# Down-weight quantization moved to the last stage, and weight sums kept per tile

### What is the reference?

```python
x = x + attn(layernorm(x), Wq, Wk, Wv, Wo)   # 16 heads, T 4096, D 2048
x = x + ffn(layernorm(x), w_gate, w_up, w_down)

def _quant_weight(w):
    scale = jnp.mean(jnp.abs(w)) + EPS
    return jnp.clip(jnp.round(w / scale), -1.0, 1.0), scale
def _quant_act(x):
    s = jnp.max(jnp.abs(x), axis=-1, keepdims=True) / 127.0 + EPS
    return jnp.clip(jnp.round(x / s), -128.0, 127.0), s
def _qlinear(x, w):
    wq, ws = _quant_weight(w); xq, xs = _quant_act(x)
    return jnp.einsum('bsi,oi->bso', xq, wq) * xs * ws
def ffn(x, w_gate, w_up, w_down):            # H 2048, I 8192
    return _qlinear(silu(_qlinear(x, w_gate)) * _qlinear(x, w_up), w_down)
```

### What was edited?

In attention and in gate and up, each magnitude sum now goes to a column of its own in `wacc` (192 columns); VectorE no longer adds it to a running total. The final scale is formed by a tree of adds over 64 columns, a transpose, and a tree in two parts (sum and rounding error) over 128 values; it runs three times. The quantization jobs of the down weight leave `_phase_C2` and stand in `_phase_C3`: 8 between the activation tiles of the first half (one before every eighth), 56 between its output blocks, four to a block. Each works in two halves of 1024 columns, with sign and magnitude on ScalarE and three thresholds on VectorE: where the largest intermediate value of a 128-channel group lies in a band (`M16`), the weight near the threshold is the mean of its two possible values. `_phase_C2` has a row maximum (`reduce_max`) per tile for that. The buffer of quantized weights is single where it was double.

```diff
-        kb.do("vector", lambda e: e.memset(wacc[:, 0:3], 0.0))
...
-                kb.wait("sync", S["wabf"], max(0, S["wabf"].v - 1))
-                src = wg_t[o] if mat == "g" else wu_t[o]
-                kb.dma("sync", wab[:, slot, :], src, S["wab%d" % slot])
+                if len(abs_done) >= 2:
+                    kb.wait("sync", S["wabf"], abs_done[-2])
+                srcw = wg_t[o] if mat == "g" else wu_t[o]
+                kb.dma("sync", wab[:, slot, :], srcw, S["wab%d" % slot])
                 kb.wait("scalar", S["wab%d" % slot])
-                kb.wait("scalar", S["wabf"], S["wabf"].v)
-                kb.do("scalar", lambda e, slot=slot: e.activation(
+                col = o if mat == "g" else 64 + o
+                kb.do("scalar", lambda e, slot=slot, col=col: e.activation(
                     wab[:, slot, :], wab[:, slot, :], AF.Abs,
-                    accum_out=wacc[:, 6:7]), inc=S["sq"])
-                ai = 0 if mat == "g" else 1
-                kb.wait("vector", S["sq"])
-                kb.do("vector", lambda e, ai=ai: e.tensor_add(
-                    wacc[:, ai:ai + 1], wacc[:, ai:ai + 1], wacc[:, 6:7]),
-                    inc=S["wabf"])
+                    accum_out=wacc[:, col:col + 1]), inc=S["wabf"])
+                abs_done.append(S["wabf"].v)
...
         srow = sb(ces, "srow", [1, 512], F32)
         ps_c2 = pst(ces, "ps_c2", [128, 4, 512])
         ps_cx = pst(ces, "ps_cx", [128, 512])
@@ -815,30 +825,114 @@
         kb.do("vector", lambda e: e.memset(M2[:, :, :], 0.0))
         kb.wait("tensor", S["h2q"], h2q_at)
 
-        def plan_ws_final(ai, base):
-            kb.wait("gpsimd", S["wabf"])
-            kb.do("gpsimd", lambda e, ai=ai: e.tensor_reduce(
-                wtot[0:1, ai:ai + 1], wacc[:, ai:ai + 1], AXC, OP.add),
-                inc=S["par"])
-            kb.wait("tensor", S["par"])
+        def plan_ws_final(acol, base, hedged=False):
+            kb.wait("vector", S["wabf"])
+            w = 32
+            while w >= 1:
+                kb.do("vector", lambda e, acol=acol, w=w: e.tensor_add(
+                    wacc[:, acol:acol + w], wacc[:, acol:acol + w],
+                    wacc[:, acol + w:acol + 2 * w]))
+                w //= 2
+            kb.do("vector", lambda e: e.drain(), inc=S["vrow"])
+            kb.wait("tensor", S["vrow"])
...
+            k = 64
+            while k >= 1:
+                x = lambda a, b: srow[0:1, a:b]
+                kb.do("vector", lambda e, k=k: e.tensor_add(
+                    srow[0:1, 256:256 + k], x(0, k), x(k, 2 * k)))
...
+                kb.do("vector", lambda e, k=k: e.tensor_copy(
+                    x(0, k), srow[0:1, 256:256 + k]))
+                k //= 2
+            kb.do("vector", lambda e: e.tensor_add(
+                srow[0:1, 0:1], srow[0:1, 0:1], srow[0:1, 128:129]))
...
-        wd_jobs += [("q", o2, q) for o2 in range(16) for q in range(4)]
...
+                col = 128 + 4 * o2 + q
+                kb.do("scalar", lambda e, col=col: e.activation(
                     wdab[:, :], wdab[:, :], AF.Abs,
-                    accum_out=wacc[:, 6:7]), inc=S["sq"])
-                kb.wait("vector", S["sq"])
-                kb.do("vector", lambda e: e.tensor_add(
-                    wacc[:, 2:3], wacc[:, 2:3], wacc[:, 6:7]),
-                    inc=S["wabf"])
+                    accum_out=wacc[:, col:col + 1]), inc=S["wabf"])
             elif job[0] == "fin":
-                plan_ws_final(2, 8)
-            else:
-                _, o2, q = job
-                kb.wait("sync", S["wabf"], S["wabf"].v)
-                kb.wait("sync", S["wdqd"], evb.get("wdq", 0))
-                kb.dma("sync", wdab[:, :],
-                       wd_t[o2][:, 16 * q:16 * q + 16, :], S["wab0"])
-                kb.wait("vector", S["wab0"])
-                kb.wait("vector", S["abs"], 3)
-                kb.do("vector", lambda e: e.tensor_single_scalar(
-                    g1w[:, :], wdab[:, :], wscol[:, 9:10], OP.is_ge))
-                kb.do("vector", lambda e: e.scalar_tensor_tensor(
-                    wdqs[:, :], wdab[:, :], wscol[:, 10:11], g1w[:, :],
-                    OP.is_le, OP.subtract), inc=S["wdq"])
-                kb.do("vector", lambda e: e.drain(), inc=S["wabf"])
-                kb.wait("sync", S["wdq"])
-                kb.dma("sync", wdq_sp[o2][:, 2048 * q:2048 * q + 2048],
-                       wdqs[:, :], S["wdqd"])
-                evb["wdq"] = S["wdqd"].v
+                plan_ws_final(128, 8, hedged=True)
...
+                    M2[:, st, :], M2[:, st, :], gabs[:, sp_, :]))
+                if st == 0:
+                    kb.do("vector", lambda e, o=o, sp_=sp_: e.reduce_max(
+                        gmax[:, o:o + 1], gabs[:, sp_, :], AX),
+                        inc=S["gu"])
+                else:
+                    kb.do("vector", lambda e, sp_=sp_: e.reduce_max(
+                        tcol[:, :], gabs[:, sp_, :], AX))
+                    kb.do("vector", lambda e, o=o: e.tensor_max(
+                        gmax[:, o:o + 1], gmax[:, o:o + 1], tcol[:, :]),
+                        inc=S["gu"])
                 evb[("ga", sp_)] = S["gu"].v
...
-        kb.settle([S["gud0"], S["gud1"], S["wdqd"]])
+        kb.settle([S["gud0"], S["gud1"]])
+        kb.do("vector", lambda e: e.tensor_single_scalar(
+            wacc[:, 0:64], gmax[:, :], wscol[:, 8:9], OP.mult))
+        kb.do("vector", lambda e: e.tensor_single_scalar(
+            wacc[:, 64:128], wacc[:, 0:64], HEDGE_LO, OP.is_ge))
+        kb.do("vector", lambda e: e.tensor_single_scalar(
+            M16[:, :], wacc[:, 0:64], HEDGE_HI, OP.is_le))
+        kb.do("vector", lambda e: e.tensor_mul(
+            M16[:, :], M16[:, :], wacc[:, 64:128]), inc=S["gmx"])
...
-        wdqb = sb(ces, "wdqb", [128, 2, 8192], BF16)
+        wdqb = sb(ces, "wdqb", [128, 8192], BF16)
...
+        wdw = sb(ces, "wdw", [128, 2048], F32)
+        sgw = sb(ces, "sgw", [128, 1024], BF16)
+        p0t = sb(ces, "p0t", [128, 1024], BF16)
+        p1t = sb(ces, "p1t", [128, 1024], BF16)
+        wdq3 = sb(ces, "wdq3", [128, 1024], BF16)
...
+        q3_jobs = [(o2, q) for o2 in range(16) for q in range(4)]
+        q3_idx = [0]
+
+        def plan_wd_q():
+            if q3_idx[0] >= len(q3_jobs):
+                return
+            o2, q = q3_jobs[q3_idx[0]]
+            q3_idx[0] += 1
+            kb.wait("sync", S["wqv"], evb.get("wfree", 0))
+            kb.dma("sync", wdw[:, :],
+                   wd_t[o2][:, 16 * q:16 * q + 16, :], S["wdb0"])
+            for h in range(2):
+                hs = slice(1024 * h, 1024 * h + 1024)
+                kb.wait("scalar", S["wdb0"])
+                kb.wait("scalar", S["wqv"], evb.get("sgread", 0))
+                kb.do("scalar", lambda e, hs=hs: e.activation(
+                    sgw[:, :], wdw[:, hs], AF.Sign, scale=-1.0))
+                kb.do("scalar", lambda e, hs=hs: e.activation(
+                    wdw[:, hs], wdw[:, hs], AF.Abs), inc=S["wqs"])
+                kb.wait("vector", S["wqs"])
+                kb.wait("vector", S["gmx"])
+                kb.wait("vector", S["wdqd"], evb.get("q3spill", 0))
+                kb.do("vector", lambda e, hs=hs: e.tensor_single_scalar(
+                    p0t[:, :], wdw[:, hs], wscol[:, 9:10], OP.is_ge))
+                kb.do("vector", lambda e, hs=hs: e.tensor_single_scalar(
+                    p1t[:, :], wdw[:, hs], wscol[:, 12:13], OP.is_ge))
+                kb.do("vector", lambda e, hs=hs: e.tensor_single_scalar(
+                    wdq3[:, :], wdw[:, hs], wscol[:, 13:14], OP.is_ge),
+                    inc=S["wqv"])
+                evb["wfree"] = S["wqv"].v
+                kb.do("vector", lambda e: e.tensor_add(
+                    p1t[:, :], p1t[:, :], wdq3[:, :]))
+                kb.do("vector", lambda e: e.scalar_tensor_tensor(
+                    p1t[:, :], p1t[:, :], 0.5, p0t[:, :],
+                    OP.mult, OP.subtract))
+                for c in range(8):
+                    co = 16 * q + 8 * h + c
+                    kb.do("vector", lambda e, c=c, co=co:
+                          e.tensor_single_scalar(
+                              p1t[:, 128 * c:128 * c + 128],
+                              p1t[:, 128 * c:128 * c + 128],
+                              M16[:, co:co + 1], OP.mult))
+                kb.do("vector", lambda e: e.tensor_add(
+                    p0t[:, :], p0t[:, :], p1t[:, :]))
+                kb.do("vector", lambda e: e.tensor_mul(
+                    wdq3[:, :], p0t[:, :], sgw[:, :]), inc=S["wqv"])
+                evb["sgread"] = S["wqv"].v
+                kb.wait("sync", S["wqv"])
+                kb.dma("sync",
+                       wdq_sp[o2][:, 2048 * q + 1024 * h:
+                                  2048 * q + 1024 * h + 1024],
+                       wdq3[:, :], S["wdqd"])
+                evb["q3spill"] = S["wdqd"].v
+            if q == 3:
```

(167 more changed lines are left out.)

1 line of the change is left out of this document (removed).

### What did one profiled run look like?

One profiled execution on the slowest core, in us unless ns is written; L12 is line 12 of the kernel. 1 busy time (PEld: TensorE's weight loads), 2 busy tenths in 40 slices (PEclk: granted clock), 3 DMA queues, 4 the chain that ended last, 5 costly groups with the idle time before them and its releaser, 6 DMA issues.

```text
span 15055.1 us, 103590 instructions; the slowest of 8 cores (14898.3 to 15055.1 us)
## 1 busy us (share of the span) xinstructions
PE 6770.7 (45%) x28918; PEld 2906.9 (19%) x28918; DVE 5390.6 (36%) x9002; ACT 2328.0 (15%) x3552; POOL 286.3 (2%) x79
## 2 busy tenths in 40 slices
PE   6579943333333333335411455544444451065057
PEld 3324411111111111112100222221121120032023
DVE  4541122333323332331255222223333337912920
ACT  2320022222222222221011111110000000000000
POOL 0000000000000000000010000000000003000000
PEclk9678865555555555556655767677667665588578
DMA  2211111000010001102201222222222221122122
GB/s 73 82 54 51 47 48 59 30 30 30 30 59 30 30 30 40 54 17 59 69 19 36 84 83 80 75 84 91 85 86 99 84 86 48 60 78 74 60 73 76
DMA packets 207194, 896.49 MB, mean 60 GB/s; under 512 B 23217, under 2 KB 39602, under 8 KB 142130
## 3 DMA queue, kind: packets, MB, share of 16 engines
q1 hardware_dynamic: 197426, 856.28, 16.4%
q0 software_dynamic: 9216, 33.56, 1.3%
HBM read 747.14 MB, written 176.16 MB: 61 GB/s over the span
## 4 chain that ended last, share of the span: by engine, by line
PE 39%; DVE 26%; DMA 14%; ACT 8%; issue 8%; DVEq 2%; SPq 1%; POOLq 1%; ACTq 1%; PEldq 0%; PEld 0%; POOL 0%
PE ps_c L926 7%; DMA wdab<-wd_t 7%; PE ps_a L330 7%; PE ps_c L935 6%; PE ps_c L1065 6%; ACT Psb L564 4%; PE ps_bt L598 4%; PE ps_b L536 3%; PE ps_b L621 2%; DMA wdqb<-wdq_sp 2%; PE ps_a L266 2%; DMA wab<-wg_t 2%; DMA wab<-wu_t 1%; DVE Psb L574 1%; DVE Ssb L550 1%
## 5 line engine op out<-in xcount | busy, mean ns | idle before, releaser
L926 PE MATMUL ps_c<-h2q,wqg 128*128 128x512 bf16 x4096 | 1137.3, 441 | 2245.5 <-DVE wqu L916 2245.5
L1065 PE MATMUL ps_c<-xq,wdqb 128*128 128x512 bf16 x4096 | 953.3, 398 | 1458.8 <-DVE xq L1051 1120.5
L330 PE MATMUL ps_a<-H,wbuf 128*128 128x512 bf16 x4096 | 1002.5, 413 | 41.2 <-issue 24.0
L935 PE MATMUL ps_c<-h2q,wqu 128*128 128x512 bf16 x4096 | 1008.2, 403 | 0.0
L926 PEld LDWEIGHTS ps_c<-h2q,wqg 128*128 128x128 bf16 x4096 | 446.4, 110 | 2904.1 <-issue 2691.8
L581 PE MATMUL ps_bt<-identb,bcols 128*1 128x128 bf16 x256 | 67.8, 265 | 1849.4 <-DVE bcols L576 1849.4
L542 ACT COPY Ssb<-ps_b 128x512 f32<-128x512 f32 x896 | 525.2, 586 | 1952.5 <-PE ps_b L536 1897.8
L1065 PEld LDWEIGHTS ps_c<-xq,wdqb 128*128 128x128 bf16 x4096 | 413.7, 102 | 1999.5 <-issue 1560.6
L598 PE MATMUL ps_bt<-identb,Psb 128*128 128x128 bf16 x4608 | 637.5, 302 | 188.3 <-DVE crow L585 119.3
L536 PE MATMUL ps_b<-kbuf,qbuf 128*128 128x512 bf16 x1152 | 596.6, 556 | 274.7 <-ACT Ssb L542 164.5
L564 ACT ACTIVATE Psb<-Ssb,cols 128x512 bf16<-128x512 f32 (+7 forms) x256 | 566.9, 2214 | 873.3 <-DVE cols L559 873.3
(11 more groups left out here) (153 smaller groups left out, 7432.5 us busy)
## 6 DMA issues: line engine op xcount, KB each, us to landing
wdab<-wd_t SPq DMA_DIRECT2D x128, 1024.0 KB, 7.6
wab<-wg_t SPq DMA_DIRECT2D x64, 1024.0 KB, 5.6
wab<-wu_t SPq DMA_DIRECT2D x64, 1024.0 KB, 5.6
wgb<-wg_t SPq DMA_DIRECT2D x64, 1024.0 KB, 7.1
wub<-wu_t SPq DMA_DIRECT2D x64, 1024.0 KB, 9.2
gu_sp<-gust SPq DMA_DIRECT2D x256, 256.0 KB, 2.4
gub<-gu_sp SPq DMA_DIRECT2D x128, 512.0 KB, 3.6
wdqb<-wdq_sp SPq DMA_DIRECT2D x32, 2048.0 KB, 8.6
```

The lines of the kernel that those rows point to most:

```text
L330: e.matmul(ps_a[:, 4 * g + strip, :], wbuf[:, fs, 128 * i:128 * i + 128], H1[:, i, col:col + 512], start=(i == 0), stop=(i == 15)),
L926: kb.do("tensor", lambda e, i=i, st=st, sp_=sp_: e.matmul(ps_c2[:, sp_, :], wqg[:, 128 * i:128 * i + 128], h2q[:, i, 512 * st:512 * st + 512],
L935: kb.do("tensor", lambda e, i=i, st=st, sp_=sp_: e.matmul(ps_c2[:, 2 + sp_, :], wqu[:, 128 * i:128 * i + 128], h2q[:, i, 512 * st:512 * st ...
L1065: e.matmul(ps_c3[:, sub, :], wdqb[:, osl, 128 * i2:128 * i2 + 128], xq2[:, i2, 512 * sub:512 * sub + 512], start=(i2 == 0), stop=(i2 == 63)),
```

### How fast was the old version?

| | |
|---|---|
| time, median of 2 runs | 15013.88 us (15012.03 to 15015.72) |
| profiled execution: time / span of its slowest core | 15056.67 us / 15055.1 us |
| TensorE matmul / VectorE / ScalarE busy | 6770.7 (45%) / 5390.6 (36%) / 2328.0 us (15%) |
| chain by engine: PE, DVE, DMA, ACT, issue | 39%, 26%, 14%, 8%, 8% |
| gate matmul L926: idle before it, released by VectorE's L916 | 2245.5 us |
| down matmul L1065: idle before it | 1458.8 us, of it 1120.5 us behind VectorE's L1051 |
| issue to landing, median: wgb / wub / wdab / wab | 7.1 / 9.2 / 7.6 / 5.6 us (1024 KB each) |
| issue to landing, median: wdqb / gub | 8.6 us (2048 KB) / 3.6 us (512 KB) |
| ScalarE exponential, 128x1024 (L564) | 1147 ns |

### Faster or slower?

The edit cost 2.7% of the run time.

The kernel takes 15478.31 us (median of 12 runs, 15254.69 to 15773.87), the kernel before 14997.36 us over 10 runs. The ratio is 1.0269 (95% interval 1.0224 to 1.0315): slower, by about 400 us. The 12 runs hold some in a slower state (a lower granted clock and a longer time), the profiled execution among them, and the ratio leaves these out, so it is not the quotient of the two medians.

What follows compares the result with a forecast made beforehand. Three serial orders, not an engine's total, were taken to set the time. The terms summed as 15014 - 259 - 1221 + 60 + 1900 = 15494 us; predicted 15,500 us, range 15,200 to 15,800.

Steps and rivals of the forecast that it cites:

- Two rivals: Down projection, jobs moved under the matmuls: VectorE's added work or a slower granted clock is the cost; block unchanged, 158 us.
- two-part scale sums, three of them: Final scale sums: the longer sums add about 60 us.
- attention term: Attention: with the sums off VectorE each head overlaps about 16 us; 16 x 16.2 = 259 us gained.
- gate/up term: Gate/up blocks: gap before the first matmul falls to 16.0 us; 2245.5 - 64 x 16.0 = 1221 us gained.
- down-projection term: Down projection: 56 serial jobs of 30.5 us cost 1708 us, eight of 24 us cost 192 us; 1900 us added.
- The way to a time that is not slower: Down-weight job takes 22 us, total about 15,010 us; chance within 2% 0.17, faster by over 2% 0.08.

### Why was the prediction right?

**The main cause.** The change moved 64 quantization jobs of the down weight out of gate and up into the down projection, and made each job longer: averaging arithmetic on VectorE, with signs and magnitudes from ScalarE ahead of it. There SyncE issues the next output block's weights only after the jobs' stores, and the load, the work of the two engines and the matmuls follow one another, so a job adds its full length. The stage grew from 2430 to 4279 us, which outweighs 1365 us won in attention and gate/up.

Two runs divide the 1849 us. With the averaging left out and the jobs in the same places, the stage took 3252 us and the kernel 14342.06 us, 0.962 of before: 1027 us are the averaging and its ScalarE lead, and 822 us are what even the short job costs there. With the short jobs put back in gate and up, the stage took 2429 us and the kernel 14156.15 us, 0.950 of before, but the 32 blocks that hold jobs took 21.1 us more each, 675 us. So moving the short jobs costs only about 150 us by these stages, or 0.012 of the kernel; the longer job in a chain that hides nothing is the greater part by far. No run has the longer job in gate and up, where its band would not yet be known: this kernel forms it after the last block.

Two rivals fell. The granted clock in the down projection was 0.61 instead of 0.70, but its matmuls were busy 953.5 against 948.7 us. And VectorE's added work alone does not set the time: it was busy 2065 of the 4279 us, and with the same work placed behind the weight load, under the matmuls, the stage took 3938 us.

**The time.** Forecast were 15,500 us and 480 us more than before. Measured were 15,478 us at the median, and a ratio of 1.0269 (1.0224 to 1.0315), about 400 us more. The forecast added four terms:

| term | forecast | measured on core 2 |
|---|---|---|
| attention, sums off VectorE | -259 us (16.2 a head) | -274 us (16.4 a head) |
| gate/up, gap of a block | -1221 us (16.0 a block) | -1091 us stage; gap 17.0 us |
| two-part scale sums, three of them | +60 us | +15 us up to the first gate matmul (two sums); the third, about 17 us, is inside gate/up |
| down projection | +1900 us | +1849 us |
| sum | +480 us | +499 us |

That the sums agree to 19 us is luck in part: gate and up gave 130 us less than forecast, and the other three terms came out 111 us better together.

**The attention term was right in mechanism and size.** VectorE adds a sum per tile in program order, and what stood behind these adds waited for them. Without the adds its score column is ready when ScalarE has done two of eight sums. ScalarE then goes from the eighth sum to the first exponential in 0.25 us, so what is left in a head's start is ScalarE's own sums (1.9 us each) and its waits for their loads (0.5 to 3.2 us each). This is read from the traces before and after; no run changed the sums alone.

**The gate/up term was too large.** It priced the gap in front of a block's matmuls at 16.0 us: 2.3 us before the load, the landing of the second weight (9.8 us) and one quantization (3.9 us). But both quantizations queue on VectorE from the first landing on: the first starts 7.8 us after the load is issued, both together take 7.6 us, and the second starts 0.23 us after the first has ended although its weight is there. That gives 2.3 + 15.7 = 18.0 us in the block at 9272 us of core 2, 17.0 us in the mean (1085.6 / 64). The release of a wait has to be priced by the engine's queue, not by the last landing alone. This makes 62 us of the 130 us. Another 22 us come from the starting point: the forecast took the 2245.5 us that core 5 waited, and core 2 waited 2223.9 us. The last 47 us are other time in the stage, the third scale sum among it.

**The down-projection term was right because two errors met, which is luck.** A job between output blocks was priced at 30.5 us and took 29.5 us ((159.3 - 41.4) / 4). One of the eight in the loop that quantizes activations was priced at 24 us and took 24.6 us, by what the 56 others leave of 1849 us. VectorE's half was priced at 9.5 us and took 8.8 us. All four wide operations (128x1024) have nothing but bf16 and were priced at up to 1.226 us. The three TENSOR_TENSOR took 0.69 us; the SCALAR_TENSOR_TENSOR took 1.23 us, so bf16 did not make it faster. The Trainium skill, "VectorE: DVE Perf Modes", section "The perf-mode tier table", puts a `tensor_tensor` on bf16 in SBUF at twice the rate of fp32; the trace agrees in direction, 0.692 us against 1.226 us for 1024 columns, a factor of 1.77. In the other direction, the eight narrow operations took 2.6 us where 8 x 0.19 = 1.5 us was allowed. The steps that the forecast rested on, load, ScalarE, VectorE and matmuls one after another in the order of SyncE's program, are each in the timeline.

**The way to a time that is not slower** named in the prediction was a job of 22 us. Its first condition, bf16 operations near 0.7 us, came true for three of the four wide ones; the second, a short ScalarE lead, did not: it is 2.4 us, twice a job, and the load of 6 us is not hidden either.

### What carries over to other kernels?

Before work is moved to a later stage, look at what is in that stage's program order, the DMA issuer's above all: here the issuer sent the next weights only after the last result's store, so four jobs of 29.5 us added their full length to a block of 41 us. Price what is added to a job in such a chain at its whole length: the averaging was 16.5 us of the 29.5 us, and it cost far more than the move. Placing the jobs behind the weight load hid 24 us a block; whether more buffers for their loads and stores would hide more was not tried. The change also held a part worth 5%: sums kept in a column per tile, so that no other engine has to read them in between. With that part kept and the short jobs back in gate and up the kernel took 14156.15 us, 0.950 of before.

### What did the runs show of the hardware?

A VectorE operation can take over a hundred times its usual time while GpSimd works. The timeline of core 2 of the kernel after, at the end of gate and up:

```profile
11082.75 0.25 DVE L1062 TENSOR_SCALAR wacc<-gmax,wscol 128x64 f32<-128x64 f32 x1
11082.91 31.39 POOL L1075 CROSS_LANE_REDUCE srow<-M 128x512 f32<-128x512 f32 x1 [3174.05 <-DVE gmax L1051]
11083.08 31.27 DVE L1064 TENSOR_SCALAR wacc<-wacc 128x64 f32<-128x64 f32 x1
...
11118.75 3.35 DVE L1089 RECIPROCAL rs2b<-M 128x512 f32<-128x512 f32 x1
11122.18 27.48 DVE L1091 TENSOR_SCALAR s2bd<-M,wscol 128x512 f32<-128x512 f32 x1
```

Two operations of one shape take 0.25 us before the reduction and 31.27 us during it, and the long one ends within 0.1 us of the reduction's end (11114.30). The Trainium skill, "SBUF — State Buffer", section "Who interferes with whom", says that VectorE in a two-port mode and GpSimd take one pair of ports for a whole instruction and the other blocks; the trace agrees for this operation, though it does not show which mode VectorE ran in. Not every operation waits: the reciprocal beside the second reduction takes 3.35 us, as the last one does, which runs alone. Such waits were there before the change too (L1002, three of 27.5 us), and here most of the time would have been spent waiting for the reduction anyway, since the next step reads its result.

The same code ran at different clocks: the projections, which the change does not touch, took 1828 us on core 6 (granted clock 0.88) and 2068 us on core 2 (0.77) of one execution. 240 us is over half of the whole effect, so a span of one core says little without its stages. The kernel before had the same split: in its first 1800 us the clock was 0.88 on cores 0, 1, 6 and 7 and 0.80 to 0.81 on cores 2 to 5. Why the clock differs between cores is not settled by these runs.
